# An adaptive-norm feed-forward kernel on one core: holding back part of the weight loads, and 17 warm-up products instead of 13

## The chip, the cores and the metric

The kernel runs on one core of a Trainium2 chip. The metric is the time of one execution on the device in microseconds (us); lower is better. Five engines work side by side and meet only at semaphores: TensorE (PE; its weight loads are listed as PEld), VectorE (DVE), ScalarE (ACT), GpSimd (POOL) and SyncE (SP), which here issues every transfer from and to memory.

## The reference, cut to what matters

For 1024 tokens with 512 features each, two linear layers with low-rank expert corrections follow each other, and the input is added at the end:

```python
x = x + _L0_ffn_ref(_L0_cond_ref(x, itok, W, Wr, A, B), W_base, b_base, W_gate, W_thr, b_thr, A2, B2)

# _L0_cond_ref: base = x W^T; logits = x Wr^T + 5 * one_hot(itok)
#   the two largest logits -> softmax -> gates (8 experts)
#   out = base + 2 * sum over experts of (x A^T) * gates, times B^T      (rank 16 per expert)
# _L0_ffn_ref:  base = y W_base^T + b_base; probabilities = softmax(y W_gate^T)
#   threshold = sigmoid(y W_thr^T + b_thr) / 8; weights = max(prob - threshold, 0), normalised
#   out = base + 2 * sum over experts of (y A2^T) * weights, times B2^T
```

## The kernel before

**Fused weights.** The kernel does not compute the first layer's output y. It multiplies the weights first: F = W^T M2T (+ an identity block, which adds the input x), where M2T holds the second layer's narrow matrices (138 columns: 128 low-rank, 8 gates, 1 threshold, 1 of padding) and its 512 base columns. Then every product with x uses F.

**Precision.** Each fp32 operand is split into a rounded high part and the low rest (`_hi`, `_lo`), and each product is three TensorE passes: hi by hi, hi by lo, lo by hi. ScalarE makes the high part of M2T and x by a copy (L283), VectorE makes the high part of W (L592, L600) and all the low parts by a subtraction (L576).

**The F stage.** W and M2T come in four slices q = 0 to 3 of 128 rows; each M2T slice has a narrow part of 240 columns and a wide part of 410. The products of slice q need slice q of W and both parts of M2T. F is 4 x 2 blocks, one in each of the 8 PSUM banks, so TensorE works through the slices in order q = 0, 1, 2, 3 (`f_pass`, L400 to L458; the operation's line is L402). The order is written out by hand.

**What comes first on TensorE.** At the very start, before any data is there, TensorE runs `WARM_UP` products of a matrix of ones with itself (L397, 128 columns each) into bank 0. Nobody reads them; the first real product on that bank begins it anew. Then come five products of a shifted identity (L409, 1 x 240 and 4 x 410 columns), and then it waits for slice 0.

**What follows.** After F come `x_narrow(0)` to `x_narrow(3)` (L387, 274 columns), which need `f_low` and `x_low` of VectorE; then G = B1 M2T, more narrow products, and the wide products of the output with the low-rank terms behind them. Gates are worked out by VectorE and ScalarE meanwhile. The output leaves tile by tile.

**The load queue.** SyncE issues the loads in one fixed order: M2T slice 0 narrow, W slice 0, M2T slice 0 wide, then for q = 1, 2, 3: W slice q, M2T slice q narrow, M2T slice q wide; then x in four chunks of 512 KB with M1T behind the first, B1, the tokens, the threshold's bias, B2T and the output's bias. Each has a semaphore of its own (`ld_w[q]`, `ld_m2[q][i]`, `ld_x[c]` and so on) that reaches 16 when it has landed. In the trace some names are cut by a pass that leaves numbers out: `B_sb` is B1, `bank` any PSUM bank, and `W_hi` is also the memory of G_hi, G_lo, B2T_hi and B2T_lo.

On VectorE and ScalarE the order ahead of `x_narrow(0)` matters here: ScalarE runs the M2T high parts, `x_high(0)`, M1T's, `x_high(1)`, the four `f_part(0, k)`, `x_high(2)`; VectorE runs the low parts of W and M2T, `x_low(0)`, M1T's, `x_low(1)`, `f_low(0)`, `x_low(2)`.

Of the kernel before, what the change touches and what calls it, by code (L numbers as in the profile page):

```python
# [36 lines left out]
MAX_THRESHOLD = 0.125  # L37
MASKED = -3.0e38
EXP_FINITE = 87.0
WARM_UP = 13  # L40
BEFORE_F = 42
BEFORE_HGT = 106
NARROW_PART = 240
# [1 line left out]

def adaln_ffn_kernel(nc, xT, itok, W, M1T, M2T, B1, B2T, b_base, b_thr, out):
    CHUNKS, _, K, CT = xT.shape
    _, Q, D = W.shape
    O = out.shape[1]
    ER = B1.shape[2]  # L50
# [25 lines left out]
    with ctx:  # L76
# [3 lines left out]
        def sem(name):  # L80
            return ctx.enter_context(nc.semaphore(name))
# [75 lines left out]
        ld_w = [sem(f"ld_w{q}") for q in range(Q)]  # L157
# [38 lines left out]
        def chunk_tok(c):  # L196
            return slice(c * CT, (c + 1) * CT)
# [5 lines left out]
        @block.sync  # L203
        def _(sp):
            def load_m2_part(q, i):
                a, b = PART[i]
                sp.dma_start(M2T_sb[:, q, a:b], M2T_rows[q, :, a:b]).then_inc(ld_m2[q][i], 16)  # L207

            load_m2_part(0, 0)
            for q in range(Q):  # L210
                sp.dma_start(W_sb[:, q, :], W_rows[q]).then_inc(ld_w[q], 16)
                for i in range(1 if q == 0 else 0, 2):
                    load_m2_part(q, i)
            sp.dma_start(xT_sb[:, :, chunk_tok(0)], xT[0]).then_inc(ld_x[0], 16)
            sp.dma_start(M1T_sb[:, :, :], M1T).then_inc(ld_m1, 16)
            for c in range(1, CHUNKS):
                sp.dma_start(xT_sb[:, :, chunk_tok(c)], xT[c]).then_inc(ld_x[c], 16)
            sp.dma_start(B1_sb[:, :, :], B1_rows).then_inc(ld_b1, 16)
            sp.dma_start(itok_sb[:, :], itok.broadcast_to([P, T])).then_inc(ld_itok, 16)
            sp.dma_start(bthr_sb[:, :], b_thr.broadcast_to([P, 1])).then_inc(ld_bthr, 16)  # L220
            sp.dma_start(B2T_sb[:, :], B2T).then_inc(ld_b2, 16)
            sp.dma_start(b_sb[:, :], b_base.broadcast_to([P, O])).then_inc(ld_b, 16)

            with sp.Fori(0, T - 2) as t:
                sp.wait_ge(out_set, t + 1)
                sp.dma_start(out_tiles[bass.ds(t, 1)], out_sb[:, bass.ds(t, 1), :]).then_inc(stored, 16)
            sp.wait_ge(out_set, T - 1)
            sp.dma_start(out_tiles[T - 2], out_sb[:, T - 2, :]).then_inc(stored, 16)
            for h in range(2):
                half = slice(h * HALF, (h + 1) * HALF)  # L230
                sp.wait_ge(out_set, T + h)
                sp.dma_start(out_tiles[T - 1, :, half], out_sb[:, T - 1, half]).then_inc(stored, 16)
# [150 lines left out]
        def _(pe):  # L383
# [11 lines left out]
            ones = nc.const_aps.tensor(1.0, [P, P], BF16)  # L395
            for _ in range(WARM_UP):
                nc.tensor.matmul(bank[0][:, 0:P], ones, ones, start=True, stop=True)  # L397
# [413 lines left out]
```

## Time and profile before

| what | value |
|---|---|
| time, median of 3 runs | 75.56 us |
| the three runs | 75.56, 73.81, 75.8 us |
| the profiled execution's own time | 74.02 us |
| its span, first to last instruction | 72.7 us |
| TensorE busy | 69.4 us, 95% of the span |
| VectorE, ScalarE, GpSimd busy | 45.4, 33.6, 10.7 us |
| read from memory | 5.55 MB |

The profiled execution took 74.02 us, of which 72.7 us are its span, so 1.3 us lie around it. A TensorE product is listed with a modelled end, and products overlap in the listing; how fast TensorE goes is read from the distance of their starts.

### The profile page before, as it was taken

The numbers are of one execution on the slowest core, as the hardware profiler recorded it, in microseconds if no ns is written. First come the engines' busy times: TensorE is split into PE (matmuls) and PEld (weight loads), VectorE is DVE, ScalarE is ACT, GpSimd is POOL, SyncE is SP. The second block draws the span as 40 slices with busy tenths as digits, with TensorE's granted clock in tenths as the row PEclk, the third lists the DMA queues.
The fourth block names the chain that finished last, engine by engine and source line by source line (L and its number), as shares of the span: only waits on it lengthen the run. The fifth ranks groups of instructions, "written<-read, shape, count | busy, mean of one in ns | idle before, by whom it ended". The sixth has DMA issues, their size and how long they took to land.

```text
span 72.7 us, 1209 instructions
## 1 busy us (share of the span) xinstructions
PE 69.4 (95%) x412; PEld 63.0 (87%) x412; DVE 45.4 (62%) x126; ACT 33.6 (46%) x89; POOL 10.7 (15%) x27
## 2 busy tenths in 40 slices
PE   5989999999999999999999999999999999999970
PEld 5479999999999999999989888898888888998860
DVE  2088995376790698896078995898694067303380
ACT  5323660852936920528993079729927960000000
POOL 2200000000599000005000060024006100000000
DMA  0998989999300000000000000000000003730356
GB/s 4 262 295 291 374 308 375 375 344 318 116 0 0 0 0 0 0 14 0 0 5 0 0 0 0 0 0 0 0 0 0 9 29 126 277 144 0 144 194 239
DMA packets 6389, 7.71 MB, mean 106 GB/s; under 512 B 752, under 2 KB 4592, under 8 KB 6384
## 3 DMA queue, kind: packets, MB, share of 16 engines
q1 hardware_dynamic: 6384, 7.65, 31.5%
q8 instruction: 3, 0.05, 0.3%
q14 instruction: 2, 0.02, 0.1%
HBM read 5.55 MB, written 2.10 MB: 105 GB/s over the span
## 4 chain that ended last, share of the span: by engine, by line
PE 91%; DMA 4%; DVE 1%; SPq 1%; issue 0%
PE bank L387 67%; PE bank L402 22%; DMA W_sb<-in_W_dram 4%; PE bank L491 3%; DVE xT_sb L754 1%; SPq L207 1%; DVE W_hi L592 0%
## 5 line engine op out<-in xcount | busy, mean ns | idle before, releaser
L387 PE MATMUL bank<-F_hi,xT_hi 128*128 128x274 f32 (+2 forms) x68 | 22.6, 332 | 0.0
L387 PE MATMUL bank<-F_lo,xT_hi 128*128 128x274 f32 (+2 forms) x68 | 22.4, 330 | 0.0
L387 PE MATMUL bank<-F_hi,xT_lo 128*128 128x274 f32 (+2 forms) x68 | 22.4, 330 | 0.0
L387 PEld LDWEIGHTS bank<-F_hi,xT_lo 128*128 128x128 f32 x68 | 12.8, 188 | 1.1
L387 PEld LDWEIGHTS bank<-F_lo,xT_hi 128*128 128x128 f32 x68 | 12.8, 188 | 1.0
L387 PEld LDWEIGHTS bank<-F_hi,xT_hi 128*128 128x128 f32 x68 | 12.8, 188 | 1.0
L728 DVE TENSOR_TENSOR xT_sb<-bank,b_sb 128x512 f32<-128x512 f32 x7 | 4.8, 691 | 8.3 <-PE bank L387 8.2
L402 PE MATMUL bank<-M2T_hi,W_lo 128*128 128x240 f32 (+1 forms) x32 | 9.2, 319 | 0.0
L283 ACT COPY hgT<-W_sb 32x128 f32<-32x128 f32 x24 | 7.1, 297 | 4.1 <-DVE W_sb L667 3.5
L576 DVE TENSOR_TENSOR xT_lo<-xT_sb,xT_hi 128x1024 fp32r<-128x1024 f32 x4 | 5.8, 1438 | 5.2 <-ACT xT_hi L283 5.2
L402 PE MATMUL bank<-M2T_lo,W_hi 128*128 128x240 f32 (+1 forms) x32 | 8.9, 330 | 0.0
L283 ACT COPY M2T_sb<-W_sb 32x128 f32<-32x128 f32 x24 | 7.1, 297 | 3.8 <-DVE W_sb L667 3.2
L402 PE MATMUL bank<-M2T_hi,W_hi 128*128 128x240 f32 (+1 forms) x32 | 6.7, 334 | 0.3 <-DVE W_hi L592 0.3
L402 PEld LDWEIGHTS bank<-M2T_lo,W_hi 128*128 128x128 f32 x32 | 6.3, 207 | 0.0
L402 PEld LDWEIGHTS bank<-M2T_hi,W_hi 128*128 128x128 f32 x32 | 5.3, 206 | 1.0 <-ACT M2T_hi L283 1.0
L283 ACT CAST M2T_hi<-M2T_sb 128x240 fp32r<-128x240 f32 (+1 forms) x8 | 3.7, 464 | 5.2 <-DMA M2T_sb<-in_M2T_dram 5.0
L402 PEld LDWEIGHTS bank<-M2T_hi,W_lo 128*128 128x128 f32 x32 | 6.1, 200 | 0.0
L283 ACT CAST xT_hi<-xT_sb 128x1024 fp32r<-128x1024 f32 x4 | 4.2, 1059 | 2.6 <-DMA xT_sb<-in_xT_dram 2.6
L387 PE MATMUL bank<-W_hi,hwT_hi 128*128 128x512 f32 (+1 forms) x18 | 5.1, 366 | 0.0
L387 PE MATMUL bank<-W_hi,hgT_hi 128*128 128x512 f32 (+1 forms) x18 | 5.1, 366 | 0.0
L283 ACT COPY xn<-bank 128x274 f32<-128x274 f32 x8 | 3.1, 391 | 4.2 <-PE bank L387 4.2
L264 POOL COPY hgT<-W_sb 32x128 f32<-32x128 f32 x8 | 2.3, 291 | 17.4 <-DVE W_sb L667 17.0
(89 smaller groups left out, 93.4 us busy)
## 6 DMA issues: line engine op xcount, KB each, us to landing
xT_sb<-in_xT_dram SPq DMA_DIRECT2D x4, 512.0 KB, 7.8
out_dram<-xT_sb SPq DMA_DIRECT2D x7, 256.0 KB, 2.0
W_sb<-in_W_dram SPq DMA_DIRECT2D x4, 256.0 KB, 4.1
M2T_sb<-in_M2T_dram SPq DMA_DIRECT2D x4, 205.0 KB, 4.2
M2T_sb<-in_M2T_dram SPq DMA_DIRECT2D x4, 120.0 KB, 3.9
M1T_sb<-in_M1T_dram SPq DMA_DIRECT2D x1, 272.0 KB, 6.5
B_sb<-in_B_dram SPq DMA_DIRECT2D x1, 256.0 KB, 8.1
B2T_sb<-in_B2T_dram SPq DMA_DIRECT2D x1, 256.0 KB, 5.5
```

What stands on the lines that cost most here:

```text
L207: sp.dma_start(M2T_sb[:, q, a:b], M2T_rows[q, :, a:b]).then_inc(ld_m2[q][i], 16)
L264: nc.gpsimd.tensor_copy(square(hgT, g, a, b), turned_square(hg_sq, g, a, b)).then_inc(hg_on_pool, 1)
L283: return nc.scalar.copy(dst, src)
L387: mm = nc.tensor.matmul(dst, lhsT, rhs, start=first and n == 0, stop=last and n == len(terms) - 1)
L402: return nc.tensor.matmul(bank[F_BANK[i][k]][:, 0:b - a], W_part[:, q, k * P:(k + 1) * P], M2T_part[:, q, a:b], start=first, stop=last)
L491: last = nc.tensor.matmul(bank[Y2_BANK[j % 2]][:, i * N2:(i + 1) * N2], hgT[:, tok(PAIR * j + i)], G_narrow[:, :], start=True, stop=True)
L576: return nc.vector.tensor_tensor(lo, whole, hi.bitcast(F32), ALU.subtract)
L728: nc.vector.tensor_tensor(out_sb[:, t, :], bank[OUT_BANK[t]][:, :], b_sb[:, :], ALU.add).then_inc(out_set, 1)
L754: nc.vector.tensor_tensor(out_sb[:, T - 1, half], bank[HALF_BANK[h]][:, 0:HALF], b_sb[:, half], ALU.add).then_inc(out_set, 1)
```

## The change

The first edit puts a wait into SyncE's queue: the load of W's slice 2 is issued only when W's slice 1 has landed. As the queue is in order, all that stands behind it waits as well. The second edit issues 17 products of ones instead of 13.

```diff
-WARM_UP = 13
+WARM_UP = 17
...
             load_m2_part(0, 0)
             for q in range(Q):
+                if q == 2:
+                    sp.wait_ge(ld_w[1], 16)
                 sp.dma_start(W_sb[:, q, :], W_rows[q]).then_inc(ld_w[q], 16)
                 for i in range(1 if q == 0 else 0, 2):
                     load_m2_part(q, i)
```

On SyncE, the load queue from its first load on (the difference of the two programs; W's four loads moved from L211 to L213 by the two new lines):

```order
 L207 DMA M2T_sb<-in_M2T_dram 128x240
-L211 DMA W_sb<-in_W_dram 128x512
+L213 DMA W_sb<-in_W_dram 128x512
 L207 DMA M2T_sb<-in_M2T_dram 128x240
 L207 DMA M2T_sb<-in_M2T_dram 128x410
-L211 DMA W_sb<-in_W_dram 128x512
+L213 DMA W_sb<-in_W_dram 128x512 [waits ld_w1]
 L207 DMA M2T_sb<-in_M2T_dram 128x240
 L207 DMA M2T_sb<-in_M2T_dram 128x410
```

The third load of W has the new wait; nothing changed its place in the row.

On TensorE, the start of its program with the change (before, the first row here is L397 and x13, and every line is two lower):

```order
L399 MATMUL bank<-const-bfloat16-1.0 128x128 x17
L411 MATMUL bank<-shifted_ident 128x240 [waits shifted_set]
L411 MATMUL bank<-shifted_ident 128x410 x4
L404 MATMUL bank<-M2T_hi,W_hi 128x240 [waits w_hi,m2_hi]
L404 MATMUL bank<-M2T_hi,W_hi 128x240
```

Four more products of ones stand ahead of the identity products; all behind them is in the same order.

## Rows read from the trace of the kernel before

**Rows 1.** The 40 slices of the span: TensorE and the transfers' share.
```profile
PE   5989999999999999999999999999999999999970
DMA  0998989999300000000000000000000003730356
```
**Rows 2.** The chain that ended last, in order: start us, us, what.
```profile
1.19 2.55 DMA W_sb<-in_W_dram
3.74 0.02 issue
3.76 0.30 DVE W_hi L592
4.07 0.14 issue
4.20 15.69 PE bank L402 x96
19.89 18.47 PE bank L387 x132
...
70.51 0.42 DVE xT_sb L754
```
**Rows 3.** Timeline of TensorE, start: start us, us, operation, idle before it and releaser.
```profile
0.78 1.55 PE L397 MATMUL bank<-const-bfloat16-1.0 128*128 128x128 bf16 x13 [0.78 <-PEq L800]
2.12 0.40 PE L409 MATMUL bank<-shifted_ident 128*128 128x240 bf16 x1
3.35 0.55 PE L409 MATMUL bank<-shifted_ident 128*128 128x410 bf16 x1
4.20 0.54 PE L402 MATMUL bank<-M2T_hi,W_hi 128*128 128x240 f32 x1 [0.31 <-DVE W_hi L592]
```
**Rows 4.** The same timeline, products of 240 columns one by one, early and later.
```profile
5.18 0.41 PE L402 MATMUL bank<-M2T_lo,W_hi 128*128 128x240 f32 x1
6.04 0.41 PE L402 MATMUL bank<-M2T_hi,W_lo 128*128 128x240 f32 x1
...
13.86 0.28 PE L402 MATMUL bank<-M2T_hi,W_lo 128*128 128x240 f32 x1
13.98 0.27 PE L402 MATMUL bank<-M2T_lo,W_hi 128*128 128x240 f32 x1
```
**Rows 5.** Two stretches: us, PE busy (products), granted clock, DMA share, GB/s.
```profile
4.20:6.40 2.20, 2.20 (x10) 1.00 0.96 291
6.40:8.60 2.20, 2.20 (x15) 1.00 0.97 342
```
**Rows 6.** Timeline of SyncE's queue, two of W's issues.
```profile
2.12 0.43 SPq L211 DMA_DIRECT2D W_sb<-in_W_dram  x1
3.54 0.43 SPq L211 DMA_DIRECT2D W_sb<-in_W_dram  x1
```
**Rows 7.** Issues of W's slice 1, W's slice 2 and x's chunk 1: KB, us to landing.
```profile
W_sb<-in_W_dram SPq DMA_DIRECT2D x1, 256.0 KB, 3.8
W_sb<-in_W_dram SPq DMA_DIRECT2D x1, 256.0 KB, 4.3
xT_sb<-in_xT_dram SPq DMA_DIRECT2D x1, 512.0 KB, 7.4
```
**Rows 8.** Timeline of VectorE and TensorE, first products of W's slices 1 and 2.
```profile
8.94 1.37 PE L402 MATMUL bank<-M2T_hi,W_hi 128*128 128x240 f32 x8
8.30 0.42 DVE L600 CAST W_hi<-W_sb 128x512 fp32r<-128x512 f32 x1
12.56 0.27 PE L402 MATMUL bank<-M2T_hi,W_hi 128*128 128x240 f32 x1
```
**Rows 9.** Timeline of ScalarE, VectorE and TensorE ahead of x_narrow(0).
```profile
15.14 1.05 ACT L283 CAST xT_hi<-xT_sb 128x1024 fp32r<-128x1024 f32 x1 [0.64 <-DMA xT_sb<-in_xT_dram]
16.23 1.23 DVE L576 TENSOR_TENSOR xT_lo<-xT_sb,xT_hi 128x1024 fp32r<-128x1024 f32 x1 [0.37 <-ACT xT_hi L283]
18.14 1.35 DVE L576 TENSOR_TENSOR F_lo<-bank,F_hi 128x240 fp32r<-128x240 f32 x4 [0.69 <-ACT F_hi L283]
19.73 0.29 PE L387 MATMUL bank<-F_hi,xT_hi 128*128 128x274 f32 x1
```
**Rows 10.** Timeline of GpSimd's B1 low part and TensorE's first use of it.
```profile
19.56 1.30 POOL L255 TENSOR_TENSOR B_lo<-B_sb,B_hi 128x512 fp32r<-128x512 f32 x1
25.81 0.27 PE L387 MATMUL bank<-M2T_hi,B_hi 128*128 128x240 f32 x1
```

## Prediction

> **What bounds the kernel now.** I read the 40 slices first. TensorE is at nine tenths from the third slice to the last but one, and transfers fill the first quarter alone [rows 1]. Next the chain that ended last: it consists of the landing of W's slice 0, 0.30 us of VectorE rounding its first half, and then TensorE from 4.20 us to 70.5 us without a gap worth naming [rows 2]. So two things can move the end: when TensorE may begin its real work, and how fast it goes through it. No load behind W's slice 0 is on the chain; a load that comes later costs nothing until it is late by more than its slack.
>
> How fast it goes is the third view, the timeline of TensorE one product at a time. Products of 240 columns start 0.215 us apart early on: four steps from 5.18 to 6.04 [rows 4]. Later they start 0.12 us apart (13.86, 13.98) [rows 4]. 240 columns in 0.215 us are 1.1 columns per ns, near the lower of TensorE's two levels (1.2 GHz); 240 in 0.12 are 2.0 per ns, which only the higher (2.4 GHz) allows. The granted clock in the profile says 1.00 in both stretches, so it is the count that tells: 10 products in the 2.2 us up to 6.40, and 15 in the 2.2 us after it though most of those are 410 columns wide [rows 5]. The rise thus comes near 6.4 us, when TensorE has had work since 0.78 us with one hole: the last identity product starts at 3.35 us, its 410 columns at the lower rate (the 240 took 0.215) last 0.36 us, and the next product starts at 4.20, so about 0.5 us stand empty [rows 3].
>
> The times themselves are the fourth thing to read. Of the four known executions two lie at 73.81 and 74.02 us (the profiled one) and two at 75.56 and 75.80, and none between. The profiled execution belongs to the lower pair, and the median of the three timed runs is in the upper. The trace shows only what the lower pair looks like.
>
> **Four more products of ones.** Thirteen take 2.12 - 0.78 = 1.34 us, so 0.103 us each, and four more 0.41 us [rows 3]. They push the five identity products back by as much: the last starts at 3.76 and is through at 4.12. The first real product started at 4.20 because it waited for VectorE's W_hi (0.31 us idle by the listing) [rows 3], which does not move. So the direct cost is nothing, with W's slice 0 for cover and 0.08 us to spare; were that slice 0.4 us earlier, the direct cost would be about 0.3 us. Bounds: 0 to +0.4.
>
> What they buy is that the hole of 0.5 us shrinks to 0.1. Whether the rate rises sooner for that, the trace cannot say; it can give both ends. If nothing changes, the term is 0. If the rise came by 4.20 already, the ten products from 4.20 to 6.40 [rows 5] would take 10 x 0.115 = 1.15 instead of 2.2 us: a gain of 1.05 us. So 0 to -1.05 in the profiled execution. In the upper pair more is to be had: 75.7 - 73.9 = 1.8 us more, and TensorE is the only bound of this kernel. At the lower rate a stretch of products takes 0.215/0.115 = 1.9 times as long, so a rise that comes some 3.8 us later costs 3.8 x (1 - 1/1.9) = 1.8 us. That would be just the distance of the pairs: the upper pair would be executions in which TensorE, with a hole in its early work, was given its full rate much later. No trace of such a run is here; it is my reading because nothing else of this size lies free on a chain that is TensorE throughout. I take it that with the hole filled the late rise becomes rare, and that the median then lies in the lower pair: -1.8 us against 75.56. Inside that pair I take a further -0.1 of the 0 to -1.05.
>
> By the Trainium skill, "TensorE: Matmul & The Clock Gate", section "What's actually happening", the throttled rate is the default and activity releases it, which is the mechanism this step rests on. The same section speaks against counting on it: it says that the number of slow products varies from run to run for the same kernel, and that for modelling the ramp costs under 1% of a typical span. By that, an estimate from the page, under 0.73 of the 72.7 us could be had, and the sum would be about 75.0 us. The trace puts 1.05 us, 1.4%, into the ramp of one execution [rows 5], more than the page allows.
>
> **The wait in the load queue.** W's slice 1 is issued at 2.12 and lands 3.8 us later, at 5.92; W's slice 2 was issued at 3.54 [rows 6, 7]. With the wait it is issued at about 5.95, 2.4 us later, and behind it on SyncE stand its M2T parts, slice 3, all of x, M1T, B1, the tokens and the biases: all issues move by up to 2.4 us. Landings move less, since before the issues ran ahead of the data: slice 2 took 4.3 us to land, while slice 0, on an idle queue, took 2.55 [rows 2, 7]. Issued at 5.95 with slice 0's latency, slice 2 lands at 8.5 instead of 7.84: +0.7 us. The nearest rows for the bounds: below, no shift at all, if the two M2T parts in flight keep the engines busy until the new bytes come; above, the full 2.4 us. I take +0.7, since slice 0's row is the same transfer on an idle queue. Less traffic beside slice 1 might bring it in sooner, but its first use is at 8.94 us [rows 8], and this gains nothing.
>
> Who is late then? W's slice 2 is rounded at 8.30 and first used at 12.56 [rows 8]: over 3 us of slack even at +0.7. The next is x's chunk 1: issued at 7.74, it lands 7.4 us later, at 15.14 [rows 7, 9], and ScalarE (1.05) and VectorE (1.23) work on it ahead of F's low parts, whose first quarter (1.35/4 = 0.34) TensorE needs at 19.73 [rows 9]. Counted back: 19.73 - 0.34 - 1.23 - 1.09 (from ScalarE's start to VectorE's) = 17.07, so 1.9 us of slack. B1's low part is done at 20.86 and used at 25.81 [rows 10]: 4.9 us. At +0.7 nothing waits; at +2.4 TensorE waits 0.5 us. If TensorE is 1.05 us earlier by the clock, the slack of 1.9 becomes 0.9, still over 0.7. Term: 0, bounds 0 to +0.5 (to +1.5 beside the full gain of the clock).
>
> **The sum.** In the profiled execution's own terms: 74.02 + 0 (products) - 0.1 (clock) + 0 (queue) = 73.9. For the median: 75.56 - 1.8 + 0 gives 73.8 for executions of the lower pair, and I forecast **73.8 us**.
>
> **Rivals.** *The hole does not matter (B).* The change would be neutral: both edits are hidden, the rise comes when it comes, and the median of some runs falls in either pair, 73.8 to 75.8, likeliest 75.2 as more of the timed runs lie above. For it: the profiled execution had the hole and yet went up at 6.4 us; the upper pair may have another cause, a late landing of W's slice 0 for one, which moves the end one for one and is the very start of the chain [rows 2]. Against it: such a landing would have to come 1.8 us late, 70% over its 2.55.
>
> *The queue drains (C, slower).* The mechanism: with SyncE asleep until 5.92, the transfers run dry, and x's chunk 1 comes late, holding ScalarE and VectorE ahead of F's low parts, so that TensorE stands at 19.73. It decides from a shift of 1.9 us on, and each us beyond costs one. At the full 2.4 us it costs 0.5: 74.5 for the lower pair and 76.1 over the shown median. Over 2% (77.07) it takes a shift of 3.4 us. For it: four fifths of the 5.55 MB stand behind the wait. Against it: slice 0's 2.55 us on an idle queue [rows 2], and the M2T parts of slice 1, issued ahead of the wait, which cover part of that. The Trainium skill, "DMA: Bandwidth & Descriptors", section "Rules for kernel authors", advises to issue a DMA early and wait on its semaphore late, so that its fixed cost overlaps; the wait here does the opposite. By that rule this case is the one that happens, with the 74.5 to 76.1 us just worked out from rows.
>
> *The wait doesn't bind.* If slice 1 landed before SyncE came to slice 2 (3.54), nothing would be held back; it lands at 5.92, so this is out.
>
> **How the numbers follow.** A (the hole mattered): 0.50, with its own range 72.9 (74.0 less the full 1.05) to 74.4 (0.5 of queue cost on top of 73.9). B: 0.38, 73.8 to 75.8. C: 0.12, 74.5 to 77. The range is 72.9 to 75.8; what is left out is most of C above the shown median and the ends of the others. About 2%, 1.5 us, is what a measurement of this kernel can tell from no change. Faster than 74.05: 0.40 of A's half and 0.08 of B, 0.48. Slower than 77.07: 0.05, nearly all in C. Within: 0.47.
>
> **What the changed profile would show.** Right if: 17 products of ones reach to 2.5 us, the last identity product starts near 3.76, the first real one still near 4.20 with hardly any idle before it; the distance of the 240-column starts falls to 0.12 us at 6.4 us or sooner; SyncE issues W's slice 2 near 5.95 and it lands near 8.5; no wait of TensorE appears near 19.7. Wrong if the rate rises at 6.4 or later as before in all executions and the times still lie in two groups, if x's chunk 1 lands after 17.1, or if the real work begins after 4.25.

## The result, and the profile after

| | before | changed |
|---|---|---|
| median of 10 runs each | 75.49 us | 74.94 us |
| lowest, highest | 73.09, 75.8 us | 74.48, 78.33 us |
| runs one by one | 73.09, 73.78, 73.81, 73.96, then 75.46 to 75.8 (6) | 74.48, 74.53, 74.71, 74.76, 74.79, 75.09, then 75.77, 76.23, 77.28, 78.33 |
| profiled execution, its span | 74.02, 72.7 us | 75.17, 73.9 us |

The ratio of the changed kernel to the one before is **1.0145, 95% interval 1.0085 to 1.0205**. It compares the undisturbed, lower executions of each kernel alone, as every ratio below does; this is why it says slower while the median over all runs fell by 0.55 us. Both numbers are right, and they belong to two different effects: the kernel before took either 73.1 to 74.0 or about 75.6 us, and most executions of the changed one lie between the two.

The chain that ended last in the changed kernel (start us, us, what; line numbers two higher than before):

```profile
2.12 4.30 DMA W_sb<-in_W_dram
6.42 0.02 issue
6.44 0.33 SPq L213
...
10.49 0.04 issue
10.54 6.66 DMA xT_sb<-in_xT_dram
17.19 0.02 issue
17.21 1.06 ACT xT_hi L285
18.27 0.02 issue
18.30 1.23 DVE xT_lo L578
19.52 0.33 DVE F_lo L578
19.85 0.14 issue
19.99 18.71 PE bank L389 x132
38.70 0.60 issue
39.30 1.18 PE bank L493 x8
```

In [rows 2] the chain left the loads at 3.74 us and was TensorE from there on. Now it runs through the wait (SyncE goes on at 6.44), the whole load queue behind it, x's chunk 1, and ScalarE's and VectorE's work on that chunk, and reaches TensorE only at 19.99. Then a second hole of 0.60 us stands ahead of y2, where before there was none.

The timeline of SyncE's queue and of TensorE in the changed kernel (start us, us, operation, idle before it):

```profile
2.60 0.91 SPq L207 DMA_DIRECT2D M2T_sb<-in_M2T_dram  x2
6.44 0.33 SPq L213 DMA_DIRECT2D W_sb<-in_W_dram  x1
```
```profile
0.78 1.97 PE L399 MATMUL bank<-const-bfloat16-1.0 128*128 128x128 bf16 x17 [0.78 <-PEq L802]
4.44 1.18 PE L404 MATMUL bank<-M2T_hi,W_hi 128*128 128x240 f32 x4
6.04 0.27 PE L404 MATMUL bank<-M2T_lo,W_hi 128*128 128x240 f32 x1
6.15 0.27 PE L404 MATMUL bank<-M2T_hi,W_lo 128*128 128x240 f32 x1
```

SyncE issues slice 2 at 6.44 instead of 3.54 [rows 6]: W's slice 1 took 4.3 us to land here, not 3.8 [rows 7]. TensorE's starts are 0.11 us apart from 6.04 on, where before they were still 0.215 apart at 6.04 [rows 4]. The first real product is 0.24 us later because W's slice 0 landed later in this execution (VectorE's first operation on it starts at 4.00, not 3.76), not because of the extra products.

What the wait did to the transfers shows in stretches of both kernels (us, PE, PEld, DVE, ACT, POOL busy, granted clock, share of the transfer engines, GB/s), before and then changed:

```profile
4.00:6.00 2.00, 1.80 (x8) 1.83 (x9) 1.59 (x6) 0.54 (x1) 0.00 (x0) 1.00 0.94 285
6.00:8.00 2.00, 2.00 (x14) 2.00 (x13) 1.79 (x5) 0.93 (x2) 0.00 (x0) 1.00 0.99 328
8.00:10.00 2.00, 2.00 (x14) 1.98 (x13) 2.00 (x5) 1.08 (x3) 0.00 (x0) 1.00 0.92 325
```
```profile
4.00:6.00 2.00, 1.88 (x8) 1.59 (x8) 1.98 (x6) 0.53 (x1) 0.00 (x0) 1.00 0.86 293
6.00:8.00 2.00, 2.00 (x15) 2.00 (x14) 1.26 (x3) 0.93 (x2) 0.00 (x0) 1.00 0.34 55
8.00:10.00 2.00, 2.00 (x14) 1.99 (x13) 1.18 (x4) 0.39 (x1) 0.00 (x0) 1.00 0.82 258
```

From 6 to 8 us the engines moved 55 GB/s in place of 328, so 2 x (328 - 55) = 546 KB were missing, and 2 x (325 - 258) = 134 KB more in the next 2 us. At 325 GB/s these 0.68 MB are 2.1 us, and x's chunk 1 landed at 17.19 instead of 15.14: 2.05 us late. That the two agree so well is in part luck. From 10 to 14 us the changed kernel moved another 0.29 MB less (289 and 306 GB/s, not 357 and 383), and up to chunk 1's landing it had moved 4.1 MB where the kernel before had moved 4.4.

The operations ahead of x_narrow(0), as in [rows 9], in the changed kernel:

```profile
17.21 1.05 ACT L285 CAST xT_hi<-xT_sb 128x1024 fp32r<-128x1024 f32 x1 [0.59 <-DMA xT_sb<-in_xT_dram]
18.30 1.23 DVE L578 TENSOR_TENSOR xT_lo<-xT_sb,xT_hi 128x1024 fp32r<-128x1024 f32 x1 [0.33 <-ACT xT_hi L285]
19.44 1.35 DVE L578 TENSOR_TENSOR F_lo<-bank,F_hi 128x240 fp32r<-128x240 f32 x4
19.99 0.36 PE L389 MATMUL bank<-F_hi,xT_hi 128*128 128x274 f32 x1 [0.20 <-DVE F_lo L578]
```

TensorE's last F product started at 19.44 as well, and full-rate products of 410 columns start 0.19 us apart, so TensorE was ready at 19.63 and stood 0.36 us.

The second hole, at y2 (the products of L493, which take the gated low-rank terms `hgT`), comes from further on. VectorE's low part of x's last chunk and GpSimd's split of B2T (L257) in the changed kernel, then the same operation of VectorE in the one before:

```profile
24.51 1.30 POOL L257 TENSOR_TENSOR W_hi<-B2T_sb,W_hi 128x512 fp32r<-128x512 f32 x1
24.68 2.21 DVE L578 TENSOR_TENSOR xT_lo<-xT_sb,xT_hi 128x1024 fp32r<-128x1024 f32 x1 [2.76 <-ACT xT_hi L285]
```
```profile
24.34 1.23 DVE L576 TENSOR_TENSOR xT_lo<-xT_sb,xT_hi 128x1024 fp32r<-128x1024 f32 x1 [2.39 <-ACT xT_hi L283]
```

It lasts 2.21 us in place of 1.23 and ends at 26.89, 1.08 us after GpSimd's end at 25.81. All of F's wide low parts, the first group's gates and ScalarE's moves follow it in order, and y2's first product waits for the last of them: its start is 0.99 us after the product before it (38.31 to 39.30), which is 0.76 more than before:

```profile
37.98 0.39 PE L387 MATMUL bank<-F_hi,xT_lo 128*128 128x512 f32 x1
38.21 1.10 PE L491 MATMUL bank<-G_narrow,hgT 128*128 128x138 f32 x8
```

That this operation of VectorE decides y2 can be read across the runs below. In every trace but one, y2 starts either 0.22 to 0.25 us after TensorE's product ahead of it, or 12.41 to 12.43 us after the end of VectorE's last low part of x. The second distance holds in seven traces: 26.89 and 39.30 here, 25.36 and 37.79 with 17 products alone, 25.90 and 38.33 with the wait ahead of slice 3, and so on. (The exception is the run in which a gate operation behind it was held too.) Had the operation taken its 1.23 us here, it would have ended at 25.91, and y2 could have started at 38.33; TensorE would have come to it only at 38.54. So the whole 0.76 us is the price of VectorE's wait.

**Where the 1.17 us between the two profiled executions went.** W's slice 0 later: +0.24. The F stage shorter (4.44 to 19.63 against 4.20 to 19.73): -0.34. Wait at x_narrow(0): +0.36. From there to the last product ahead of y2: +0.07. Wait at y2: +0.76, and +0.08 inside y2. Sum 1.17, and nothing after y2 differs.

### The profile page after: what moved, and what is told of

Same layout as the page of the kernel before. It is cut to its first block, busy times and chain, and to the rows that moved or that the text cites. A ratio compares the mean times of both kernels' runs of the same rounds, so it can differ in the third digit from the quotient of the medians.

```text
span 73.9 us, 1217 instructions
## 1 busy us (share of the span) xinstructions
PE 69.9 (95%) x416; PEld 63.0 (85%) x416; DVE 45.5 (62%) x126; ACT 33.5 (45%) x89; POOL 9.7 (13%) x27
## 4 chain that ended last, share of the span: by engine, by line
PE 69%; DMA 15%; SPq 7%; DVE 3%; issue 2%; ACT 1%
PE bank L389 66%; DMA xT_sb<-in_xT_dram 9%; DMA W_sb<-in_W_dram 6%; SPq L207 3%; PE bank L493 3%; DVE xT_lo L578 2%; SPq L213 2%; ACT xT_hi L285 1%; SPq L216 1%; SPq L217 1%; DVE xT_sb L756 1%; DVE F_lo L578 0%
## 5 line engine op out<-in xcount | busy, mean ns | idle before, releaser
L578 DVE TENSOR_TENSOR M2T_lo<-M2T_sb,M2T_hi 128x240 fp32r<-128x240 f32 (+1 forms) x8 | 4.0, 494 | 1.4 <-ACT M2T_hi L285 1.4
```

Source lines behind the costliest of these rows:

```text
L578: return nc.vector.tensor_tensor(lo, whole, hi.bitcast(F32), ALU.subtract)
```

## The experiments

Runs of the kernel before, made beside all of these, fell in two groups every time: with the ten above, of 101 executions 53 took 74.9 us or more (median 75.53) and 48 took 74.0 or less (median 73.36). I count that upper group for each kernel below.

**17 products alone.**

```diff
-WARM_UP = 13
+WARM_UP = 17
```

> The 17 products of ones without the wait in the load queue. Theory 1 (the queue drains: the wait alone costs the time, the warm-up products cost nothing and bring the rate's rise forward by a few tenths): the lower times are 73.4 to 73.8 us, the transfers are as before (slice 1's third transfer issued at 3.5, x's chunk 1 landed near 15.1), y2's products start near 38.2, and the times near 75.6 that the kernel before shows become rare. Rival (the four products themselves delay or disturb the start): the lower times are 74.3 to 74.8 as in the changed kernel, and the wait alone would be neutral.

Measured: median 73.67 us (73.38 to 74.31, 12 runs), none of 12 in the upper group, where the kernel before had 12 of 24 (median 74.39). Ratio 1.0061 (1.0022 to 1.0099). The expectation's theory holds: the products remove the upper group. They do not speed up the lower one, which is if anything 0.6% slower. In the trace y2 starts 0.41 us after the product before it, not 0.23, and its first group of products lasts 0.08 us longer: the collision of VectorE and GpSimd is here too (VectorE's operation took 1.62 us), without any wait in the queue.

**The wait alone.**

```diff
+                if q == 2:
+                    sp.wait_ge(ld_w[1], 16)
```

> The wait in the load queue with 13 products of ones. Theory 1: it carries the whole loss, so the lower times are 74.8 to 75.3 us (those of the changed kernel and about 0.3 for a later rise of the rate), x's chunk 1 lands near 17, TensorE's first product with x is 0.2 to 0.5 us late, and a group near 76.5 to 77 stands beside it if the hole in TensorE's early work is what makes the upper group. Rival (the products are to blame): times as before, 73.1 to 74.0 and 75.5 to 75.8.

Measured: median 75.36 us (74.89 to 76.06, 6 runs), ratio 1.0264 (1.0198 to 1.0331) to the lower group. None of the six is among the times of 73.1 to 74.0, and the run above has already cleared the products; the rival falls. But this run does not price the wait: five of its six times are where the upper group lies, and the group near 76.5 to 77 that I expected did not come. Its profiled execution, at 75.38 us, has the late rise, and is the first trace of that kind. TensorE in it, around the rise of its rate:

```profile
4.44 1.18 PE L404 MATMUL bank<-M2T_hi,W_hi 128*128 128x240 f32 x4 [0.54 <-DVE W_hi L594]
5.42 1.05 PE L404 MATMUL bank<-M2T_lo,W_hi 128*128 128x240 f32 x4
6.27 1.05 PE L404 MATMUL bank<-M2T_hi,W_lo 128*128 128x240 f32 x4
7.12 0.56 PE L404 MATMUL bank<-M2T_hi,W_hi 128*128 128x410 f32 x1
7.47 0.55 PE L404 MATMUL bank<-M2T_hi,W_lo 128*128 128x410 f32 x1
...
8.79 0.35 PE L404 MATMUL bank<-M2T_hi,W_lo 128*128 128x410 f32 x1
8.98 0.35 PE L404 MATMUL bank<-M2T_hi,W_hi 128*128 128x410 f32 x1
```

Products of 240 columns 0.21 us apart, then products of 410 columns 0.35 us apart, 1.2 columns per ns, until the start at 8.50; from 8.79 on 0.19 us apart. The rise comes near 8.7 us, 2.7 later than in the changed kernel, and there is no wait at x_narrow(0) in this execution, since TensorE itself is late: it first needs F's low parts at 20.86, and they are made from 19.27 on. At y2 TensorE waited 0.19 us (its start at 39.52 is 0.42 us after the product before it), where 17 products without the wait waited 0.18. So in this execution, where the rate rises late, the wait in the queue is nearly hidden. F took 16.42 us from 4.44 to 20.86, against 15.53 in the kernel before and 14.46 with 17 products alone. The granted clock of the profile reads 1.00 here as well, so in these traces the starts tell the level, not that column.

**Nine products, no wait.**

```diff
-WARM_UP = 13
+WARM_UP = 9
```

> Nine products of ones instead of 13, no wait in the queue: the hole in TensorE's early work grows from 0.5 to about 0.9 us. Theory (the hole decides whether the rate rises early or some 3.8 us later): all or nearly all executions are in the upper group, 75.0 to 76.0 us, median near 75.5, where 13 products gave half and 17 none. Rival (the upper group has another cause, and 17 products removed it by chance): half and half as with 13, median 73.5 to 75.

Measured: median 75.55 us (75.2 to 75.89, 6 runs), all 6 in the upper group; the kernel before had 12 of 18 in it. The same place in its trace, the first product at the full distance being the one at 9.17:

```profile
4.79 1.18 PE L402 MATMUL bank<-M2T_hi,W_hi 128*128 128x240 f32 x4 [1.07 <-DVE W_hi L592]
8.85 0.48 PE L402 MATMUL bank<-M2T_hi,W_hi 128*128 128x410 f32 x1
9.17 0.35 PE L402 MATMUL bank<-M2T_hi,W_lo 128*128 128x410 f32 x1
9.37 0.35 PE L402 MATMUL bank<-M2T_hi,W_hi 128*128 128x410 f32 x1
```

A hole of 1.07 us by the listing, and a rise at 9.1. With 17 products alone the four first real products took 0.68 us in all, and the rate had risen before them: the last identity product started at 3.66 and took 0.34 us, where it started at 3.77 and took 0.55 in the changed kernel.

```profile
3.66 0.34 PE L409 MATMUL bank<-shifted_ident 128*128 128x410 bf16 x1
4.67 0.68 PE L402 MATMUL bank<-M2T_hi,W_hi 128*128 128x240 f32 x4 [0.68 <-DVE W_hi L592]
```

Note that this one has a hole as well, of 0.68 us, ahead of its first real product, and kept its rate through it. In this execution a hole behind the rise did not lower the rate again. Where the hole stood before the rise, as with nine and 13 products, the rise came at 9.1 and 8.7 behind the larger holes (1.07 and 0.54 us listed) and at 6.4 behind the smaller one (0.31). The runs changed the number of products and the hole together, so which of the two decides they don't say.

**The wait on slice 0 in place of slice 1.**

```diff
-                    sp.wait_ge(ld_w[1], 16)
+                    sp.wait_ge(ld_w[0], 16)
```

> The changed kernel with the wait on W's slice 0 in place of slice 1. Slice 0 lands at 3.7 to 4.0 us and SyncE comes to the wait at 3.54, so the queue is held back by 0.3 to 0.6 us in place of 2.9. Theory 1: the engines' rings do not run dry, all loads land within 0.5 us of those of the kernel before, and the time is that of 17 products alone, 73.4 to 73.8. Rival (any wait in the queue costs, as SyncE pays a fixed price to go on): half or more of the changed kernel's loss stays, 74.2 or above.

Measured: median 73.62 us (73.11 to 74.15, 12 runs), ratio 1.0051 (1.0010 to 1.0091), none in the upper group. SyncE issued slice 2 at 3.67 instead of 3.54. At this length of hold the wait costs nothing that shows against 17 products alone (1.0061); the rival falls.

**The wait on slice 1, but ahead of slice 3.**

```diff
-                if q == 2:
+                if q == 3:
                     sp.wait_ge(ld_w[1], 16)
```

> The changed kernel (17 products) with the same wait on W's slice 1, but ahead of the load of slice 3 instead of slice 2. SyncE comes there at 4.97 us, slice 1 lands at 5.9 to 6.4, so the hold is 1.0 to 1.5 us in place of 2.9, and slice 2's 580 KB are still in the rings. Theory (a shift of x's chunk 1 costs only beyond its slack, about 1 us with the early rise of the rate): x's chunk 1 lands 0 to 0.8 us late, TensorE does not wait, and the time is 73.4 to 73.8 as without the wait. Rival (cost goes with the length of the hold): 0.4 of the loss of 1.3 us stays, 74.1 to 74.3.

Measured: median 74.32 us (74.19 to 75.12, 6 runs), ratio 1.0151 (1.0083 to 1.0219). The hold was 1.4 us (slice 3 issued at 6.40, not 4.97), and by the medians half of the changed kernel's loss against 17 products alone stays: 74.32 - 73.67 = 0.65 of 1.27 us. By the ratios, which compare each with runs made beside it, the two kernels are not told apart (1.0151 and 1.0145). My expectation missed, and the trace says where: TensorE waited 0.26 us at x_narrow(0) (18.83 to 19.09) and 0.69 at y2. Its rate had also risen sooner, by 4.9 us instead of 6.0, so the rival's number of 74.1 to 74.3 does not show that cost goes with the length of the hold.

```profile
23.52 1.30 POOL L257 TENSOR_TENSOR W_hi<-B2T_sb,W_hi 128x512 fp32r<-128x512 f32 x1
```
```profile
23.78 2.12 DVE L578 TENSOR_TENSOR xT_lo<-xT_sb,xT_hi 128x1024 fp32r<-128x1024 f32 x1 [2.76 <-ACT xT_hi L285]
38.33 1.18 PE L493 MATMUL bank<-G_narrow,hgT 128*128 128x138 f32 x8 [0.53 <-issue]
```

GpSimd ends at 24.82, VectorE at 25.90: 1.08 us apart again, as in the changed kernel. B1 lands later, GpSimd's two splits move with it, and the second falls onto VectorE's operation.

**GpSimd's split of B2T held until F's low parts are made.**

```diff
                     pool.wait_ge(f_mm, 2 * K)
+                    pool.wait_ge(f_lo, 2 * K)
```

> The changed kernel, with GpSimd's split of B2T held back until VectorE has made all low parts of F, so that it no longer runs beside VectorE's low part of x's last chunk. In the changed kernel's trace that operation took 2.21 us beside GpSimd's, against 1.23 without, and TensorE stood 0.6 us ahead of y2's first product. Theory 1 with a second step (the late B1 and B2T push GpSimd's work onto VectorE's, and this makes y2 late): the operation is back at 1.23 us, the idle time of 0.6 goes, and the lower times are 0.6 to 0.9 us under those of the changed kernel, 73.8 to 74.1. Rival (y2 is late because x comes late, whatever GpSimd does): the same times as the changed kernel within 0.2.

Measured: median 75.49 us (74.88 to 78.11, 6 runs), ratio 1.0262 (1.0200 to 1.0324): no gain. VectorE's operation was back at 1.23 us, and 0.42 us of idle time stayed ahead of y2. GpSimd's split now ran from 28.54 to 30.65, and one of VectorE's gate operations stood beside it:

```profile
29.52 0.19 DVE L645 TENSOR_REDUCE pick<-ranked 128x4 f32<-128x32 f32 x1
29.74 0.96 DVE L646 TENSOR_TENSOR first<-rank,pick 128x32 f32<-128x32 f32 x1
30.73 0.19 DVE L647 SCALAR_TENSOR_TENSOR rest<-first,logit 128x32 f32<-128x32 f32 x1
```

An operation of 0.19 us with two inputs lasted 0.96, to 30.70, just behind GpSimd's end; the reduction ahead of it, with one input, took its 0.19 us beside the same operation of GpSimd. I had moved the collision, not removed it.

**The split moved behind GpSimd's moves of the first group**, where VectorE is idle, once without the wait and once with it. Its code is the same, called after the first four moves; GpSimd waits for its last result each time before it goes on.

```diff
-            for ld, whole, hi, lo, hi_set, lo_set in (
+            split(ld_b1, ...)
...
                     moves += 1
+                if g == 0:
+                    pool.wait_ge(hg_on_pool, moves)
+                    split(ld_b2, ...)
```

> 17 products, no wait, and GpSimd splits B2T only after its moves for the first group, at 35 us, when VectorE is idle, instead of beside VectorE's low part of x's last chunk (which took 1.62 us there, 1.23 alone). Theory (GpSimd's work beside VectorE's holds the latter, and y2's first product is at the edge of its wait): the operation is back at 1.23 us, the first y2 group takes 0.94 instead of 1.18 us, and the time falls by 0.2 to 0.3 us against 17 products alone, 73.1 to 73.5. Rival (no effect, or the split now delays the moves of the second group): 73.4 to 73.8 or above.

> The changed kernel, wait and all, with GpSimd's split of B2T after its moves for the first group. Holding it until F's low parts were made had only moved the collision: VectorE's gates then stood 0.84 us beside it. Theory (of the changed kernel's loss, the 0.6 us idle ahead of y2 and 0.24 in it come from this collision): that idle goes, and the lower times are 0.6 to 0.8 us under the changed kernel's 74.5 to 75.1, near 74.1; what stays is TensorE's wait for x's chunk 1 at the first product with x. Rival (y2's wait comes from the late x alone): within 0.2 of the changed kernel's, 74.5 or above.

Measured without the wait: median 73.68 us (73.17 to 75.74, 12 runs, one in the upper group), ratio 1.0018 (0.9979 to 1.0058), where 17 products alone had 1.0061. VectorE's operation took 1.23 us. In the trace y2 started 0.23 us after the product before it again. The intervals overlap, so a gain of time is not shown. With the wait: median 74.92 us (74.07 to 76.69, 6 runs), ratio 1.0158 (1.0051 to 1.0264). The idle time ahead of y2 was gone (0.94 us for its first group, no hole), but the median did not fall: x's chunk 1 landed at 17.56 in this execution, and the hole at x_narrow(0) was all that remained.

```profile
20.36 0.36 PE L391 MATMUL bank<-F_hi,xT_hi 128*128 128x274 f32 x1 [0.49 <-DVE F_lo L580]
```

**x's chunk 1 taken up after F's first parts**, with the wait and the moved split, then its control without the wait, and last with the wait and the split in its old place.

```diff
-            x_high(1)
...
             for k in range(K):
                 f_part(0, k)
+            x_high(1)
             x_high(2)
...
-            x_low(1)
             f_low(0)
+            x_low(1)
```

> The changed kernel with its wait, GpSimd's split of B2T moved as before, and x's chunk 1 taken up later: ScalarE and VectorE make F's first high and low parts ahead of those of chunk 1, whose first use is x_narrow(2), 3 us after x_narrow(0). Theory (of the wait's cost the part left is TensorE's wait at x_narrow(0) for F's low parts, which stand behind the late chunk 1): that wait of 0.5 to 0.9 us goes, all of the wait's cost is then removed without removing the wait, and the time is 73.2 to 73.9 us. Rival (the late loads hit somewhere else as soon as this is mended, at x_narrow(2) or in W's slices): 74.3 or above.

> The same without the wait: 17 products, split of B2T moved, chunk 1 taken up later. Nothing waits for chunk 1 without the wait in the queue, so theory and rival both give the time of 17 products with the split moved, 73.2 to 73.7 us; a faster one would mean that F's low parts were late there too. It is the control for the run with the wait: the difference of the two is what the wait still costs, 0 to 0.3 by the theory, 0.8 or more by the rival.

> The changed kernel with its wait and with x's chunk 1 taken up after F's first parts, but GpSimd's split of B2T in its old place beside VectorE's low part of x's last chunk. It completes the square of the two mends: with the split moved alone the median was 74.92 us, with both 73.73. Theory (two separate costs that follow each other): TensorE does not wait at x_narrow(0), VectorE's low part of the last chunk is held until 1.08 us after GpSimd's end (up to 2.2 us long) and TensorE stands up to 0.8 us ahead of y2, 74.2 to 74.7. Rival (chunk 1's place alone is enough): 73.5 to 73.9.

| 17 products and | median (runs) | ratio to the lower group before |
|---|---|---|
| wait, both mends | 73.73 us (12) | 1.0049 (1.0021 to 1.0077) |
| no wait, both mends | 73.49 us (12) | 0.9994 (0.9953 to 1.0036) |
| wait, chunk 1 later only | 73.76 us (12) | 1.0016 (0.9971 to 1.0060) |
| wait, split moved only | 74.92 us (6) | 1.0158 (1.0051 to 1.0264) |
| wait, neither (the change) | 74.94 us (10) | 1.0145 (1.0085 to 1.0205) |

The two instructions in another order take away, by the medians, 1.2 of the 1.3 us that the wait costs, with the wait in place: 74.94 against 73.76. The ratios put the wait's cost lower, 1.0145 against 1.0061, which is 0.6 us; two traces put it between, 0.94 us (0.36 at x_narrow(0), 0.84 at y2, less the 0.26 at y2 that 17 products alone have). What the order gives back is 1.0145 against 1.0016, or 0.95 us. In the run with both mends F's low parts were made from 17.98 on, TensorE went from F to x without a hole, and VectorE's low part of chunk 1 came behind them:

```profile
17.98 1.34 DVE L579 TENSOR_TENSOR F_lo<-bank,F_hi 128x240 fp32r<-128x240 f32 x4
19.84 1.23 DVE L579 TENSOR_TENSOR xT_lo<-xT_sb,xT_hi 128x1024 fp32r<-128x1024 f32 x1 [0.52 <-ACT xT_hi L287]
```

The last row of expectations was wrong by its theory and right by its rival: the chunk's place alone is enough. In that execution B1 had landed later still (GpSimd's work on it began at 22.58, not 21.87), and the subtraction of B2T's split came only at 26.33, behind VectorE's operation; GpSimd met it with B1's split instead, VectorE took 1.85 us, and y2 started 0.52 us after the product before it. How much of the wait's cost each of the two holes has depends on when B1 lands, and the square of four does not add up to a fixed share for y2.

**15 products**, no wait, split moved.

```diff
-WARM_UP = 13
+WARM_UP = 15
```

> 15 products of ones, no wait, split of B2T moved. 13 gave 30 of 52 executions in the upper group so far, 17 gave one of 36, 9 gave 6 of 6. Theory (the hole's length decides, here about 0.3 us): few or none in the upper group, between 0 and 2 of 10, and the lower ones at 73.1 to 73.5 us, a little under 17's since a W slice that lands early is not kept waiting. Rival (the number decides only by chance): half of them in the upper group.

Measured: median 73.65 us (72.85 to 75.64, 12 runs), one of 12 in the upper group, ratio 1.0002 (0.9956 to 1.0047). The upper group by number of products: 9: 6 of 6; 13: 53 of 101; 15: 1 of 12; 17 without the long wait: 1 of 48. (With the long wait and chunk 1 taken up later it is 2 of 24; where chunk 1 stands in its old place the wait itself lifts times to 74.9 and over, and the count says nothing.)

The version that I would keep is the one without the wait and with both mends: 73.49 us (72.83 to 74.42) with none of 12 above 74.9, where the kernel before had a median of 73.68 in the same series with 13 of 30 above it. Against the lower group it gains nothing (0.9994); it beats both kernels because none of its 12 executions was in the upper one.

## Why the prediction was wrong

I forecast a median of 73.8 us in 72.9 to 75.8, which is 1.76 us less than before; the median is 74.94, inside, but only 0.55 us less, and by the ratio above the lower executions are 1.45% slower. The step that failed is *The wait in the load queue*, where the prediction took +0.7 us of shift and a cost of 0. The shift was 2.05 us, and TensorE stood 0.36 us at x_narrow(0) and 0.76 at y2. Rival C held the first of these, nothing in the prediction the second. Two of its own signs of being wrong came true: chunk 1 landed after 17.1 (17.19), and the real work began after 4.25 (4.44, for slice 0's later landing).

- **The products' direct cost: 0.** Right. They ended before the first real product could start, and W's slice 0 was the limit in the changed kernel. The 0.08 us to spare is not much, though: in the run with the wait on slice 0 the chain began with the products themselves.
- **The upper group is TensorE's late rise, and filling the hole removes it.** The first half is right and now shown: in two executions above 75 us the rise came at 8.7 and 9.1 us. That more products remove the group is shown too (6 of 6 with nine, none of 12 with 17); that they do it by filling the hole is not. The size I had worked out, a rise 3.8 us later for 1.8 us of time, was made from one trace with its rise at 6.4. Against that one the late rise of the run with the wait alone came 2.3 us later and made F 0.89 us longer; the full 1.96 us is its distance to the trace with the rise near 3.5. The term of -1.8 us on the median is what happened to the 17 products alone, 73.67 us against a forecast of 73.8, with some luck in it: the two known lower times, 73.81 and 74.02, were near the top of a group whose median is 73.36.
- **A further -0.1 within the lower group.** In the changed kernel's trace the rise came at 6.0 instead of 6.4, in that of 17 products alone near 3.5, yet the lower executions did not get faster (1.0061). In that trace F took 14.46 us, not 15.53: 1.07 us less, all of the 1.05 that the prediction had as its bound. Of it 0.47 went to a later landing of W's slice 0, 0.18 to waiting at y2 and 0.08 inside y2, and 0.35 are left (73.67 against 74.02). The profiled 74.02 is itself above every timed run of the lower group. No trace of a run near 73.3 with 13 products is there, so whether the rate rises as early as 3.5 us in those is open.
- **The other sum, "about 75.0".** The estimate of under 0.73 us taken from 75.56 gives 74.8. The traces decide against that bound: 1.96 us lie between F with the rise near 3.5 and F with the rise at 8.7, which is 2.7% of the span of 72.7.
- **Issue at 5.95.** It was 6.44. I took slice 1's landing from one row, 3.8 us; it took 4.3 in the changed kernel.
- **The shift of the landings, +0.7.** Wrong: 2.05 us for x's chunk 1. I had taken slice 2's latency on an idle queue and assumed that later transfers would shift by as much. What was missed is that bytes not moved from 6 to 10 us are not made up later: before, the engines were at 0.92 or more of their time, so there was no idle time in which to catch up. The bound of 2.4 was the nearer end.
- **The slack of chunk 1, 1.9 us.** 0.14 us too much: the count back left out the step from F's low part to TensorE ("19.85 0.14 issue" in the chain above). TensorE was ready 0.10 us earlier (19.63, not 19.73), and the changed kernel waited 0.36 us. The last run with the wait shows that the place of chunk 1 in the two engines' order carried the loss.
- **B1 has 4.9 us of slack, nothing waits for it.** True of TensorE, and the wrong question. GpSimd's work on B1 and B2T moved by 2 to 3 us, onto VectorE's, whose chain leads to y2. The prediction had no term for two engines that can't work side by side; in the changed kernel it was 0.76 us of idle time on TensorE. The trace before had a sign of it: one of VectorE's low parts of x took 2.08 us beside B1's low part [rows 10] and ended at 21.96, 1.10 us behind it.

Rival C named one mechanism of the two and its place. Its price was made with a shift of 2.4 us and a cost that starts at 1.9 us of shift; with 2.05 us of shift and TensorE 0.10 us earlier, that arithmetic gives 0.22 us, and with the missing 0.14 the 0.36 that were measured. Of the Trainium skill's advice in "DMA: Bandwidth & Descriptors", section "Rules for kernel authors" (issue a DMA early, wait late), the runs bear out the direction: by the medians a hold of 0.13 us cost nothing, one of 1.4 us 0.65, and one of 2.9 us 1.3.

**What stays open.** Four of the changed kernel's ten executions took 75.8 to 78.3 us, and two of these have a mean granted clock of 0.978; 17 products without the wait gave one at 75.74 and none above. The wait's executions are thus more scattered as well as later, and no profile of one above 76 us is there to say what TensorE waited for.

## What to carry to other kernels

A wait put into a saturated load queue costs the bytes that don't move meanwhile, and the later loads pay for them; count the slack of the first consumer that stands *ahead of* something urgent in its engine's order, and reorder that before blaming the load. Where the runs of a kernel fall in two groups, look at the start of TensorE: a few products more, for free while the first load is under way, can be worth more than any edit behind them. When loads move, ask also which operations of VectorE and GpSimd now meet. And judge the two edits of a change apart, as here one gained about 1.9 us in half of the executions, and the other, beside it, lost 0.6 to 1.3.

## What the runs showed of the hardware

VectorE's subtraction with both inputs in SBUF (128 x 1024) takes 1.23 us alone. Beside a subtraction of GpSimd's that started before it, it ended 1.08 us after GpSimd's end, whatever the start: 25.81 and 26.89 in the changed kernel, 24.82 and 25.90 with the wait ahead of slice 3, 24.28 and 25.36 with 17 products alone; 1.08 to 1.10 in eight traces. An end that follows GpSimd's so closely speaks for waiting and not for running slower. The Trainium skill, "SBUF — State Buffer", section "SBUF: two separate sides", calls the port pair of the two engines an exclusive lock, held for a whole instruction; the traces agree, down to the gate operation of 0.19 us that lasted 0.96 beside GpSimd's split.

TensorE's full rate came at 6.4 us with 13 products of ones in one execution, at 8.7 in another of the same number (with the wait), at 9.1 with nine, and with 17 at 6.0 in one and near 3.5 in another. With 13 products the kernel before has two groups of times, 2.2 us apart.
